# Gathered attention with score rows of tokens by heads, float32 keys turned by rank at eviction, and an unrolled batch loop

### What does this kernel compute?

```python
c_kv = x @ W_dkv                                   # 32 wide
I = where(local, inf, index_scores); I = where(causal, -inf, I)
_, idx = top_k(I, 96)                              # 64 local keys, 32 far ones by rank
key_c = (c_kv @ W_uk)[idx]; value = (c_kv @ W_uv)[idx]
query_r = _pope(c_q @ W_qr, angles_q)              # softplus, then turned by position
key_r = _pope((x @ W_kr)[idx], angles_k)           # softplus, then turned by RANK
scores = (q_c . k_c + q_r . key_r) * (64 + 32) ** -0.5
out = softmax(scores) @ value                      # 8 heads
```

### What does the change do?

The batch loop is written out four times, and the barriers between the programs and the clearing of semaphores go; semaphores count on through the batches. In the bridge the rank tables, the bfloat16 splits and the way of the queries through DRAM go; queries stay float32 and are written with four token quarters on four groups of 32 partitions. In attend a score row is one of 16 tokens by 8 heads, and a tile's scores fill four PSUM banks. The gather yields content and rope keys of a quarter in 32 partitions; their three bfloat16 parts are summed in PSUM. The rope half is multiplied by a cosine and a sine table of ranks at eviction, and scored against the turned and the swapped query. A matrix product adds the mask of other tokens' keys and of the local window before the scores. Values are turned from the gathered content keys by transposes.

```diff
@@ the loop
-        with nc.Fori(0, B) as b:
+        for b in range(B):
...
-                nc.all_engine_barrier()
@@ bridge, TensorE
-            def turn(m):
-                mm(bank, k.soft_kr[32:64, 0, tile(m // 2)], k.rot_tab[:, e * 512:(e + 1) * 512], ...)
-            def take_off(m, q):
-                mm(bank.rearrange("p (r d) -> p r d", d=32), C("neg_bf").bitcast(BF), rank_dst(m, q), ...)
+            def into_quarters(bank, weight, c):
+                for h in range(4):
+                    for q in range(4):
+                        last = mm(bank[32 * q:32 * q + 32, h * P:(h + 1) * P].rearrange("p (n t) -> p n t", t=16),
+                                  weight[:, (4 * c + h) * 32:(4 * c + h + 1) * 32], quarters[:, q, :, :], start=True, stop=True)
@@ bridge, queries: no split into three parts, no store and load; the swapped copy
-            store_rope(0)
-            store_content(0)
...
+            for q in range(4):
+                for e in range(2):
+                    lo, hi = 32 * q + 16 * e, 32 * q + 16 * (1 - e)
+                    sp.dma_start(k.qs[lo:lo + 16, :, :], k.qa[hi:hi + 16, :, :]).then_inc(a.q_swapped.sem, 16)
@@ attend, TensorE
-                for e in range(2):
-                    for j in range(i + 1):
-                        last = mm(k.Z[0:96, e, :], k.CX[:, j, :], onehot[:, n % 2, j, e * 512:(e + 1) * 512], ...)
-                for r in range(RB):
-                    for j in range(i + 1):
-                        last = mm(k.Y[0:96, r // 4, (r % 4) * P:(r % 4 + 1) * P], k.XR[:, j, q * RB + r, :],
-                                  onehot[:, n % 2, j, r * P:(r + 1) * P], start=(j == 0), stop=(j == i))
+                for j in range(i + 1):
+                    hot = onehot[:, n % 2, j, :].rearrange("p (n q t) -> p q n t", q=4, t=16)
+                    for part in range(3):
+                        for kind in range(2):
+                            for q in range(4):
+                                last = mm(bank[quarter(q), kind * 256:(kind + 1) * 256].rearrange("p (n t) -> p n t", t=16),
+                                          k.CX[:, j, part, kind * 32:(kind + 1) * 32], hot[:, q, :, :], ...)
-                for q in range(8):
-                    t, out = 8 * o + q, reg[:, q // 4, (q % 4) * P:(q % 4 + 1) * P]
-                    mm(out, KC[:, i % 2, t, :], q3c[:, :, GR * t:GR * t + GR], start=True, stop=False)
-                    last = mm(out[:, 0:96], KR[:, i % 2, t, :], q3r[:, :, GR * t:GR * t + GR], start=False, stop=True)
+                for q in range(4):
+                    mm(k.PS[:, q, :], C("sel")[:, q * 64:(q + 1) * 64].bitcast(BF), mask, start=True, stop=False, ...)
+                for query, key in ((k.qc, k.kc4), (k.qb, k.kb4)):
+                    for w in range(NW_T):
+                        for q in range(4):
+                            mm(S4[:, q, w, 0:SLOTS], query[quarter(q), 16 * n:16 * n + 16, :]..., key[quarter(q), ...], ...)
+                for m, (query, key) in enumerate(((k.qc, KC), (k.qa, KA), (k.qs, KS))):
+                    for w in range(NW_T):
+                        for u in range(4):
+                            for q in range(4):
+                                last = mm(S4[quarter(u), q, w, SLOTS:], query[quarter(q), t0:t0 + 4, :]...,
+                                          key[quarter(q), i % 2, 4 * w + u, :, :]..., start=False, stop=(m == 2), ...)
+            def turn_values(i, w):
+                for u in range(4):
+                    last = nc.tensor.transpose(bank[:, tile(u)], KC[:, i % 2, 4 * w + u, :, :]..., C("ident"))
@@ attend, ScalarE and VectorE
-                    last = ve.tensor_reduce(SN[32 * g:32 * g + 32, :, 8 * o:8 * o + 8].rearrange("p h t -> p t h"),
-                                            part, AX.X, ALU.add)
+                op(kept(KC, n), by_token(gathered(n)[:, 0:256]), ACT.Copy).then_inc(a.kept_content.sem, 1)
+                for K, trig, signal in ((KA, 0, a.kept_cosine), (KS, 1, (a.kept_sine0, a.kept_sine1)[n % 2])):
+                    ve.tensor_tensor(kept(K, n), by_token(gathered(n)[:, 256:512]), table, ALU.mult).then_inc(signal.sem, 1)
-                ve.tensor_reduce(nmax[:, i % 2, :], SC[:, i % 2, :, :], AX.X, ALU.max, negate=True).then_inc(a.jmax_ready, 1)
+                ve.tensor_reduce(nmax[:, i % 2, :, :], S4, AX.X, ALU.max, negate=True).then_inc(a.jmax_ready.sem, 1)
+                for q in range(4):
+                    for w in range(NW_T):
+                        last = op(SC[:, i % 2, q, w, :], S4[:, q, w, :], ACT.Exp, bias=bias[:, i % 2, q, w:w + 1], scale=SCALE,
+                                  accum_out=rsum[:, i % 2, q, w:w + 1])
```

More of the change, by code:

```diff
@@ L62, in layout @@
     r = Columns()
-    for name, width in (("rot_c", FAR * 32), ("rot_s", FAR * 32)):
+    for name, width in (("sel", 2 * P), ("mask_a", 3 * P)):
         r.add(name, width)
@@ L111, in constants @@
     th = theta[p % HALF]
[L112 to L115, removed]
+    col = np.arange(P)
+    pos = (WIN * (col // 16) + col % 16)[None, :] + 16 * (p // 32)[:, None]
+    for name, q, way in (("tab_a", np.arange(L)[None, :], sgn), ("tab_q", pos, sgn),
+                         ("tab_b", np.where(pos < WIN, pos, 2 * pos - (WIN - 1)), sgn),
+                         ("tab_r", WIN + np.arange(FAR)[None, :], -sgn)):
+        put(name + "_c", np.cos(th[:, None] * q))
+        put(name + "_s", np.sin(th[:, None] * q) * way[:, None])
     m, s = (p % WIN)[:, None], np.arange(SLOTS)[None, :]
@@ L162, in __init__, with start @@
         self.full, self.jobs, self.read = full, {}, None
-    def start(self, pe, job, read, count):
-        assert job not in self.jobs, job
-        self.jobs[job] = len(self.jobs) + 1
+    def start(self, pe, b, job, read, count):
+        assert (b, job) not in self.jobs, (b, job)
+        self.jobs[b, job] = len(self.jobs) + 1
         if self.read:
             pe.wait_ge(*self.read)
-        self.read = (read, count)
-    def more(self, job):
-        self.jobs[job] = len(self.jobs) + 1
@@ L176, in nth, with more, __init__, __call__ @@
-    def nth(self, job):
-        return self.jobs[job]
+        self.read = read(b, count)
+    def more(self, b, job):
+        self.jobs[b, job] = len(self.jobs) + 1
+    def nth(self, b, job):
+        return self.jobs[b, job]
+class Signal:
+    def __init__(self, sem, a_pass):
+        self.sem, self.a_pass = sem, a_pass
+    def __call__(self, b, count):
+        return self.sem, b * self.a_pass + count
 class Signals:
     def __init__(self, make):
[L185 to L297, removed]
-        self.next_var = sem("next_var")
-        self.next_logvar = sem("next_logvar")
-        self.next_rstd = sem("next_rstd")
-        group = self.of_stores
-        self.out_stored0 = sem("out_stored0")
-        self.out_stored1 = sem("out_stored1")
@@ new lines, in sem @@
+        def sem(name, a_pass):
+            return Signal(make(name), a_pass)
+        self.x_kept = sem("x_kept", 1)
+        self.dve_step = make("dve_step")
+        self.xnT_ready = sem("xnT_ready", 1)
+        self.qi_ready = sem("qi_ready", 1)
+        self.ki_ready = sem("ki_ready", 1)
+        self.relu_ready = sem("relu_ready", 8)
+        self.pool_sum = sem("pool_sum", 9)
+        self.score_ready = sem("score_ready", 3)
+        self.far_idx_kept = sem("far_idx_kept", 3)
+        self.far_idx_ready = sem("far_idx_ready", 1)
@@ new lines, in __init__ @@
+        self.far_idx_stored = sem("far_idx_stored", 64)
+        self.hT_lo_ready = sem("hT_lo_ready", 4)
+        self.hT_hi_ready = sem("hT_hi_ready", 4)
+        self.sq_ready = sem("sq_ready", 16)
+        self.clip_ready = sem("clip_ready", 4)
+        self.lnn_ready = sem("lnn_ready", 4)
+        self.rn_ready = sem("rn_ready", 4)
+        self.parts_ready = sem("parts_ready", 16)
+        self.ab_ready = sem("ab_ready", 16)
+        self.normed = sem("normed", 16)
+        self.v_ready = sem("v_ready", 8)
@@ new lines, in __init__ @@
+        self.v_shifted = sem("v_shifted", 224)
+        self.max_ready = sem("max_ready", 8)
+        self.prob_ready = sem("prob_ready", 8)
+        self.recip_ready = sem("recip_ready", 8)
+        self.prob_normed = sem("prob_normed", 8)
+        self.pT_ready = sem("pT_ready", 8)
+        self.o_ready = sem("o_ready", 8)
+        self.x1_ready = sem("x1_ready", 2)
+        self.sqh_ready = sem("sqh_ready", 2)
+        self.lnh_ready = sem("lnh_ready", 2)
+        self.rstdh_ready = sem("rstdh_ready", 2)
@@ new lines, in __init__ @@
+        self.hn_ready = sem("hn_ready", 2)
+        self.gelu_ready = sem("gelu_ready", 6)
+        self.hid_ready = sem("hid_ready", 6)
+        self.x2_ready = sem("x2_ready", 2)
+        self.latent_queries = sem("latent_queries", 1)
+        self.latent_keys = sem("latent_keys", 1)
+        self.latents_kept = sem("latents_kept", 1)
+        self.mu_abs = sem("mu_abs", 1)
+        self.mu_exp = sem("mu_exp", 1)
```

(248 more changed lines are left out.)

1257 lines of the change are left out of this document (495 added, 762 removed).

### What does the profiler show before the change?

The page is one execution under the profiler, slowest core; times in us unless marked ns, Lnnn a source line. Parts: engine busy times, 40 slices in busy tenths (PEclk is TensorE's granted clock), DMA queues, the critical chain, the costliest instruction groups (busy, mean ns, idle before and its releaser), DMA issues. The chain is left out here.

```text
span 1184.1 us, 23070 instructions
## 1 busy us (share of the span) xinstructions
PE 965.1 (81%) x8624; PEld 563.3 (48%) x8624; DVE 802.6 (68%) x1627; ACT 657.0 (55%) x1676; POOL 269.7 (23%) x198
## 2 busy tenths in 40 slices
PE   3788979688688987878769897978976889796895
PEld 2253452467335344356633534436762353534673
DVE  3645879498453697859827289786973539885985
ACT  1365557466436565747544656565663654674674
POOL 0322640000042372000103247000102307500000
PEclk9999989899689999889979998898978999987997
DMA  8010000774001010167301001037620100016650
GB/s 295 1 32 9 19 21 33 126 125 72 9 9 25 9 24 20 53 131 124 47 8 28 6 10 24 20 93 126 110 26 7 32 1 19 16 32 141 116 82 8
DMA packets 236477, 61.91 MB, mean 52 GB/s; under 512 B 221152, under 2 KB 231904, under 8 KB 236000
## 3 DMA queue, kind: packets, MB, share of 16 engines
q1 hardware_dynamic: 236352, 60.28, 25.2%
HBM read 45.45 MB, written 7.47 MB: 45 GB/s over the span
## 5 line engine op out<-in xcount | busy, mean ns | idle before, releaser
L2037 DVE TENSOR_REDUCE xnT<-PS 32x64 f32<-32x192 f32 x256 | 90.8, 355 | 35.8 <-ACT V L1914 32.6
L1663 PE MATMUL PS<-onehot,CX 128*96 128x512 bf16 x320 | 87.5, 407 | 32.4 <-DVE onehot L2012 28.5
L1898 ACT ACTIVATE KC<-PS 96x1024 bf16<-96x1024 f32 x64 | 65.0, 1016 | 59.0 <-PE PS L1663 58.9
L800 ACT ACTIVATE S<-PS,nmax 128x128 f32<-128x128 f32 x256 | 89.9, 396 | 13.1 <-DVE nmax L1036 13.1
L1883 POOL TENSOR_TENSOR SC<-SC,jrec 128x1280 f32<-128x1280 f32 x12 | 28.9, 2409 | 289.9 <-DVE jrec L2069 289.9
L1673 PE MATMUL PS<-onehot,XR 128*96 128x128 bf16 x1280 | 86.9, 225 | 1.1 <-DVE KR L2020 1.0
L1673 PEld LDWEIGHTS PS<-onehot,XR 128*96 128x96 bf16 x1280 | 80.6, 128 | 10.6 <-DVE KR L2020 7.4
L788 ACT ACTIVATE sq<-PS 128x512 f32<-128x512 f32 x64 | 38.1, 595 | 81.1 <-PE PS L448 60.5
L715 POOL TENSOR_TENSOR S<-S,rrec 128x1024 f32<-128x1024 f32 x32 | 60.7, 1896 | 78.3 <-DVE rrec L1041 78.2
L1701 PE MATMUL PS<-q3c,KC 96*128 96x128 bf16 x512 | 62.8, 227 | 14.7 <-DVE xnT L2037 11.7
L447 PE MATMUL PS<-hT,wts 128*128 128x512 f32 x128 | 70.3, 632 | 5.1 <-ACT hT L778 4.0
(11 more groups left out here) (246 smaller groups left out, 2278.2 us busy)
## 6 DMA issues: line engine op xcount, KB each, us to landing
q3c<-q_scratch SPq DMA_DIRECT2D x96, 96.0 KB, 3.3
q3r<-q_scratch SPq DMA_DIRECT2D x96, 96.0 KB, 3.7
idxb<-idx_scratch SPq DMA_DIRECT2D x32, 256.0 KB, 3.7
xn<-idx_scratch SPq DMA_DIRECT2D x32, 256.0 KB, 4.5
v<-v SPq DMA_DIRECT2D x56, 128.0 KB, 2.3
q_scratch<-q3s SPq DMA_DIRECT2D x16, 384.0 KB, 2.8
consts<-consts_dram SPq DMA_DIRECT2D x1, 2691.5 KB, 9.0
wts<-weights_dram SPq DMA_DIRECT2D x1, 2560.0 KB, 20.0
```

The lines of the kernel that those rows point to most:

```text
L800: last = op(S[:, i, h, :], reg[:, h // 4, (h % 4) * P:(h % 4 + 1) * P], ACT.Exp, bias=nmax[:, i, h:h + 1], accum_out=rsum[:, i, h:h + 1])
L1663: last = mm(k.Z[0:96, e, :], k.CX[:, j, :], onehot[:, n % 2, j, e * 512:(e + 1) * 512], start=(j == 0), stop=(j == i))
L1898: op(KC[:, i % 2, :, :].rearrange("p t (g r) -> p t g r", g=GR)[:, :, :, q * RB:(q + 1) * RB], k.Z[0:96, :, :].rearrange("p a (r g t) -> p ...
L2037: last = ve.tensor_reduce(SN[32 * g:32 * g + 32, :, 8 * o:8 * o + 8].rearrange("p h t -> p t h"), part, AX.X, ALU.add)
```

### How long did it take before?

| | |
|---|---|
| median of the timed runs | 1182.34 us |
| profiled execution: its own time as the profile's span | 1184.1 us |
| TensorE busy | 965.1 us (81%), 8624 matrix products |
| VectorE busy | 802.6 us (68%) |
| ScalarE busy | 657.0 us (55%) |
| GpSimd busy | 269.7 us (23%) |
| DMA | 61.91 MB, 25% of 16 engines on the hardware queue |

### What happened to the run time?

Run time went up by 2.7%.

The changed kernel takes 1214.87 us (median of four runs, 1213.2 to 1216.53) against 1182.08 us of the kernel before measured beside it: a ratio of 1.0274 with a 95% interval of 1.0229 to 1.0319. It is slower. The profiled execution has a span of 1211.4 us.

The account below looks back on a forecast made before the run. It took TensorE's order of work and the last tile's chain to bound the attention, and engine hand-offs the bridge. Savings of 12 (bridge), 11 (attention) and 2 us (barriers, loop), times four, took 100 off 1182.3: 1080 us, between 1025 and 1145.

Parts of the forecast that it names:

- Bridge, 37 us down to 25: Bridge: without rank-turned tables, their evictions and query splitting, the feed-forward chain with two softplus rounds remains, 25 us instead of 37.
- 2 us a batch for the loop and its barriers: Batch loop: dropping the barriers and the loop saves 2 us, times four batches.
- Far scores of 32 by 32, 4 to 6 us a tile: Attention, TensorE: the 96 far products of a tile should take 4 to 6 us.
- the rival in which they don't overlap (20 us): Attention: far products take 20 us a tile instead of 5, 240 us in the run, 1320 us total; slower overall 0.07.
- Gathers, 26 us a batch: Attention, TensorE: four quarter-wide bfloat16 products of 256 columns take 0.11 us, so gathers take 26 us a batch.
- "TensorE then stays near 75 us, waits about 6 us for the first tile's softmax", and a last chain of 20 us, 96 us in all: Attention: TensorE's work, the first softmax wait and the last tile's chain give 96 us a batch instead of 107.5.
- VectorE and ScalarE relieved, so time comes back: Attention: far-score reductions leave VectorE (23 us a batch); ScalarE's key evictions (16 a batch) shrink from 1024 to 256 columns.

Follow-up runs that it names:

- the gating: Changed kernel with output copies ahead of exponentials, plus VectorE's gating and residual ahead of the next tile's rope eviction and reciprocals: 1184.2 us, ratio 0.9971 to the kernel before.
- the chain's start: Maximum ahead of the next rope eviction, weighing before gathering; alone on the changed kernel 1207.75 us; after copies and gating, with a content eviction moved, 1155.5 us.

### Why was the prediction wrong?

The prediction was 1080 us, faster, in a range of 1025 to 1145; measured were 1214.87 us, slower by 2.7%. The main cause is the order of work in the new attention's queues. Each tile's output copies stood on ScalarE behind the next tile's exponentials, and TensorE's next gathers stood behind the product that needs those copies: 90.6 us of waiting in the run, 11.8 us before the change. With nothing changed but the order on three engines (called the reordered kernel here) it took 1155.5 us, a ratio of 0.9759 to the kernel before where the change has 1.0274. With the output copies alone put ahead of the exponentials it took 1188.33 us, half of that.

- *Bridge, 37 us down to 25, and 2 us a batch for the loop and its barriers.* The bridge is right in the main. From first product to first product it went from 38.2 to 27.7 us in the second batch and lost 38 us over the run, where the prediction had 48. Project and bridge together lost 39 us, so of the 8 us for the barriers next to nothing shows.
- *Far scores of 32 by 32, 4 to 6 us a tile, and the rival in which they don't overlap (20 us).* The 96 products of a tile took 4.6 us, of which a pause is 1.5 us. The rival didn't come true; the time came out on the other side in another way.
- *Gathers, 26 us a batch.* Mis-sized: 142.4 us in the run are 35.6 us a batch. 24 products took 0.70 us at full clock, not 0.65, and up to 1.3 us behind a wait. TensorE was busy for 84 us a batch in the attention instead of 75, mostly by this. It mattered little for the outcome: with two thirds of these products left out, in the change's own order, the kernel still took 1198.98 us.
- *"TensorE then stays near 75 us, waits about 6 us for the first tile's softmax", and a last chain of 20 us, 96 us in all.* This is the step that failed (its terms also add up to 101 us, not 96, which is 20 us in the run of a miss of 135). It charged the softmax chain to the first and the last tile only and took it as hidden behind gathers in tiles 1 and 2, without laying the three fixed orders side by side. In tile 1 of the second batch the maximum began 4.0 us after the last far score, because the next tile's rope eviction was ahead of it. The exponentials followed, and only then 3.6 us of copies. TensorE stood 6.4 us before the output product for them, 6.1 us in tile 2 and 8.8 us in tile 3; over the run such waits are 22.7 us a batch. The attention took 130.8 us on average (523.0 over four), 35 more than predicted. The reordering takes 16 of these back. The other 19 stay in the reordered kernel: TensorE is busy for 81.5 us in it and not 75, the last chain took 22 us in its second batch (27 in the changed kernel) and not 20, and it still waits a batch for the normalisation (7.1 us), the one-hot matrices (6.1 us) and the output copies (5.5 us).
- *VectorE and ScalarE relieved, so time comes back.* The relief came: VectorE's busy time in the attention fell from 313 to 199 us in the run. It shortened nothing: with VectorE 114 us less busy the attention is 66.5 us longer, and in the reordered kernel it is 460 us against 456.5 before.

Why the order matters so much more than in the kernel before is argued here from the code; no run shows it by itself. There the local scores were masked into SBUF and the far ones reduced into it, so TensorE could score ahead. Now a tile's scores occupy four of eight PSUM banks until the last exponential has read them. The tile's turn of maximum (2.29 us over 2048 columns), exponentials (3.6 us), and normalisation (3.9 us in two halves) stands between two tiles, and every item that a queue puts in between adds to it. On ScalarE, VectorE and GpSimd the Trainium skill (Perfetto Trace Analysis, "Tensor Engine Instruction (MATMUL, LD_WEIGHTS)") says that the execution queue is strictly first in, first out. The trace agrees: the copies, ready from 531.1 us, started at 537.4, right behind the last exponential.

Part of the loss follows from these waits. TensorE stood from 534.7 to 541.1 us, and the granted clock of the 72 gather products from 544.2 us was 0.50; they took 4.03 us. In the reordered kernel, where a wait of 1.6 us stood before them, they took 2.15 us at a clock of 1.00. The gathers' busy time fell by 11 us in the run when the order was mended.

Open: what sets the pauses of 0.6 to 2.7 us in the middle of gathers, far scores and weighing, for which no releaser shows. They are 34 us in the run in the changed kernel. Of these, the 15.3 us before far scores were 14.5 us with a third of the gather products and 11.9 us with the order mended; the kernel before has no such pause over 0.6 us inside its attention. A wait for data would hardly come at fixed counts, as these do.

### What carries over to other kernels?

When a change rebuilds a stage, write the fixed orders of all engines side by side for one tile in the middle, and put each tile's own chain (scores, maximum, exponentials, evictions) through them before summing busy time. A queue item for an older tile that is ready belongs ahead of an item for a newer tile that still waits. When mending such an order, expect the wait to move. Here the output copies ahead of the exponentials gave 30 us, the gating after that next to nothing, and the chain's start next to nothing alone but 25 us after the other two: 61 us together.

### What did the runs show of the hardware?

VectorE's one-hot comparisons stretch while GpSimd multiplies. In the changed kernel, the timeline of VectorE and GpSimd around tile 0's normalisation:

```profile
513.82 3.93 POOL L1696 TENSOR_TENSOR SC<-SC,jrec 128x1024 f32<-128x1024 f32 x2 [61.42 <-DVE jrec L1845]
...
514.55 3.87 DVE L1823 TENSOR_SCALAR onehot<-idxb,consts 128x1024 bf16<-128x1024 f16 x3
...
519.01 1.26 DVE L1823 TENSOR_SCALAR onehot<-idxb,consts 128x1024 bf16<-128x1024 f16 x3
```

The same three comparisons take 3.87 us beside GpSimd and 1.26 us without it. Taken one by one, the first three took 1.44, 2.11 and 0.48 us; the first ended at 515.99 and the second at 518.02, each 0.3 us behind the end of the GpSimd instruction beside it (515.71 and 517.75). VectorE's evictions from PSUM that ran beside GpSimd just before, 0.41 to 0.43 us each, are not stretched. The Trainium skill (SBUF — State Buffer, "Terms") says that VectorE and GpSimd take a shared pair of SBUF ports by an exclusive lock for a whole instruction; the trace agrees for the comparisons, whose ends follow those of GpSimd's instructions. The reordered kernel has such a stretch of 4.52 us for four comparisons, against 1.67 us elsewhere.

Products on 32 by 32 tiles ran far closer together than one at a time: 192 records of 0.26 to 0.42 us each, of 96 float32 products with 128 columns, in 3.1 us, 32 ns a product. Sixteen products of 64x64 in project took 1.10 us, 69 ns a product. And the clock was lower the smaller the share of the attention in which TensorE was busy: 0.89 to 0.92 with the order mended (326 of 460 us busy), 0.83 to 0.85 in the changed kernel (337 of 523 us), and 0.74 to 0.76 with a third of its gathers (279 of 504 us).
